# DLRM tower with a two-layer CIN: layer 2's tiles from 32 rows of x1 by 4 rolled fields, one set of rolled tiles for both layers, the turns written out, PSUM outputs doubled, the gathers let run ahead

## The chip, the core and the metric

One Trainium2 chip, one NeuronCore of it. The metric is device time of one execution in microseconds (us), as the median over several runs. The engines are named as in the profile: PE (TensorE) multiplies, PEld is its weight load, DVE (VectorE) and ACT (ScalarE) work on tiles, POOL (GpSimd) gathers, SP (SyncE) issues most of the DMAs.

## What is computed

The input is 512 samples. For each of 32 fields, a row of 64 numbers is looked up in the field's table. On these 32 x 64 numbers h0 of a sample two layers work, all in fp32:

```python
e = stack([tbl_f[ids[:, f]] for f in range(32)], axis=1)          # (512, 32, 64)
def cin(h, h0, W, b):                                             # every row of h times every row of h0
    Wr = W.reshape(W.shape[0], h.shape[1], h0.shape[1])
    return relu(einsum('bhd,bmd,ohm->bod', h, h0, Wr) + b[None, :, None])
x1 = cin(e, e, W1, b1)                                            # 128 rows out; rows 0..63 go on
x2 = cin(x1[:, :64], e, W2, b2)                                   # 64 x 32 products in, 128 rows out
z = concat([x1[:, 64:], x2], axis=1).sum(axis=-1)                 # (512, 192)
h = relu(concat([z, dense_ctx], axis=1) @ W_top1 + b_top1)
y = relu(h @ W_top2 + b_top2) @ W_top3                            # (512, 1)
```

## The kernel before

The work is cut into 32 **units** of 16 samples (U = 32); a unit's numbers are 1024 columns (16 samples x 64). A **tile** is 128 rows of products of two rows, 128 x 1024 in fp32; PE multiplies each tile with a 128 x 128 weight block into PSUM, in two matmuls of 512 columns for each pass.

Data's way. POOL gathers a unit's table rows (4 indirect DMAs, line 191) into one of two buffers and stores them twice into a DRAM scratch called rows (line 199), so that field f + shift can be read without wrapping. SP loads tiles from rows: rep (each field four times), roll (four tiles of the fields shifted by 0..15), x_sides (four small loads for the pairs 16 fields apart), and for layer 2 hb (four tiles, each of 8 fields repeated 16 times). It also copies rows of x1 from SBUF to SBUF into xa (four tiles, each of 16 rows of x1 repeated 8 times; lines 249 to 251). One such load or copy is 512 KB; the four x_sides are 512 KB together.

Layer 1 of unit u, L1(u) below: DVE forms feat1 = rep x roll, two tiles in an instruction (line 331: pair 0, then feat_x from x_sides, then pair 1), and splits feat_x with ACT's help (line 312). PE multiplies the four tiles and feat_x (lines 487 and 495). ACT drains the sum from PSUM with relu into x1, 16 small instructions (line 409).

Layer 2, L2(u): DVE forms feat2 = xa x hb for 16 tiles, again two in an instruction, **pairs 0 to 7** (line 357), into a ring of 8 tiles. Nine tiles are multiplied whole in fp32. Seven are split: ACT rounds them (part, line 403), DVE forms the remainder (rest, line 308; four such instructions, **rest 0 to 3**, one of half width), and PE makes three fp32r passes for such a tile. ACT drains x2 in 16 instructions, in place.

The order is written out by hand for each engine, with semaphores. DVE and PE go L1(0), L1(1), L2(0), L1(2), L2(1) and so on; from unit 1 on the turns are hardware loops whose waits are held in registers. There is one PSUM tile of two banks for x1 and one for x2, so PE waits for ACT's drain before it starts the next sum. SP paces the loads for L1(t+2) behind DVE's steps of L1(t+1) and the loads for L2(t+1) behind those of L2(t). The head (three small layers) runs at the end, its first layer for 480 samples before L2(31).

Of the kernel before, what the change touches and what calls it, by code (L numbers as in the profile page):

```python
# [12 lines left out]
P = 128  # L32
BANK = 512
B, F, D = 512, 32, 64
NC = 2
# [6 lines left out]
A_ARR, B_ARR = 4, 4  # L42
HG, MG = 64 // A_ARR, F // B_ARR
T2 = A_ARR * B_ARR
L1T = 1 + T1
PER = L1T + T2
FAR = "far"


FORM1 = ((0, 1), (FAR,), (2, 3))  # L50
MULT1 = (0, 1, 2, FAR, 3)
STEPS = len(FORM1) + T2 // 2
RING = 8

SPLIT = ((4, 5), (7,), (10, 11), (12, 13))
RESTS = (4, 5, 6, 7)
GRING = 2
HI = 1 + len(SPLIT)
# [6 lines left out]

# [3 lines left out]
def build(nc, ids, offs, table, w1a, w1b, w1x, minus, b1, w2, b2, wt1z1, wt1z2, bt1, wt2, bt2, wt3, ctxT, out):  # L69
    rows = nc.dram_tensor("rows", (U, 2 * F, N), F32, kind="Internal").ap()  # L70

    def fields(offset, dims):

        return bass.AP(rows.tensor, offset * N, [[2 * F * N, U]] + [[s * N, n] for s, n in dims] + [[1, N]])

    rep_src = fields(0, [(1, F), (0, Q)])
    roll_src = [fields(4 * t, [(1, F), (1, Q)]) for t in range(T1)]
    x_src = [[bass.AP(rows.tensor, side * XF * N + c * BANK, [[2 * F * N, U], [N, XF], [0, XC], [1, BANK]])
              for c in range(NC)] for side in range(2)]
    b_src = [fields(MG * j, [(0, HG), (1, MG)]) for j in range(B_ARR)]  # L80

    store_dst = [bass.AP(rows.tensor, copy * F * N, [[2 * F * N, U], [NG * D, Q], [N, F], [1, NG * D]]) for copy in range(2)]

    ctx = ExitStack()
    with ctx:
# [12 lines left out]
        idx_now = sb("idx_now", [P, 2, NG], I32)  # L98
        gathered = [sb(f"gathered{g}", [P, NG * D]) for g in range(2)]
# [535 lines left out]
```

## Time and profile before

| what | value |
|---|---|
| median of 3 runs | 1119.67 us (1119.22 to 1120.98) |
| the profiled execution | 1120.74 us, span 1119.1 us |
| PE busy | 1072.4 us, 96% of the span |
| DVE busy | 1002.8 us, 90% |
| ACT busy | 556.9 us, 50% |
| POOL busy | 344.8 us, 31%, all in the first 18 of 40 slices |
| DMA | 250.56 MB; the queue that SP fills takes 80.6% of the 16 DMA engines' span |

The span is the time from the first to the last instruction in the profiled execution. Busy time of PE is modelled at its ends, so it doesn't say how well PE is used; the chain of work in order of time, and the idle time before groups, do.

### The profile page before, as it was taken

Reading aid. Unit: us, or ns where it says so; the run is one execution under the profiler, and the core shown is the slowest. Engines: PE = TensorE matmul, PEld = TensorE weight load, DVE = VectorE, ACT = ScalarE, POOL = GpSimd, SP = SyncE. Lnnn points to the kernel's source line nnn. Section 1 sums busy time; section 2 is a strip of 40 time slices with the busy share of each in tenths; the row PEclk is TensorE's granted clock in tenths of the full one; section 3 lists DMA queues with packets and bytes.
Section 4 is the critical chain, followed back from the end, with each engine's and each line's share of the span. In section 5 each row is a group of like instructions: output and inputs, shape, how many; then the busy total and the mean of one; then the engine's idle time right before and its main releaser. Section 6 shows DMA issues by size and latency. Waiting matters only on the chain.

```text
span 1119.1 us, 13364 instructions
## 1 busy us (share of the span) xinstructions
PE 1072.4 (96%) x3144; PEld 584.2 (52%) x3144; DVE 1002.8 (90%) x519; ACT 556.9 (50%) x2285; POOL 344.8 (31%) x227
## 2 busy tenths in 40 slices
PE   0689999999999999999999999999999999999999
PEld 0254555555555555555555555555555555555555
DVE  2487999999999999999999999999999999999973
ACT  0245544456554545655454565545456554545634
POOL 5565877676667776650000000000000000000000
PEclk9899999999999999999999999999999999999999
DMA  6999899989999999998988888898888899888430
GB/s 183 269 292 263 239 249 241 259 234 250 256 260 246 246 246 241 250 261 233 259 202 215 221 213 230 236 249 206 213 215 222 229 239 249 204 213 217 110 98 1
DMA packets 85634, 250.56 MB, mean 224 GB/s; under 512 B 18857, under 2 KB 19369, under 8 KB 85498
## 3 DMA queue, kind: packets, MB, share of 16 engines
q1 hardware_dynamic: 72570, 238.01, 80.6%
q0 software_dynamic: 13024, 12.43, 4.7%
q8 instruction: 3, 0.05, 0.0%
q14 instruction: 5, 0.04, 0.0%
q10 hardware_dynamic: 32, 0.03, 0.0%
HBM read 174.82 MB, written 8.39 MB: 164 GB/s over the span
## 4 chain that ended last, share of the span: by engine, by line
PE 91%; DMA 4%; DVE 2%; SPq 1%; issue 1%; ACT 1%; POOL 0%; DVEq 0%; ACTq 0%; POOLq 0%
PE x_ps L487 88%; DMA hb<-rows 1%; DMA xa<-x 1%; PE x_ps L495 1%; DMA roll<-rows 1%; DVE feat L357 1%; PE x_ps L561 1%; ACT x L409 1%; DVE rest L308 1%; SPq L247 0%; DMA rows<-gathered 0%; PE head_ps L552 0%; PE head_ps L551 0%; SPq L241 0%; POOL gathered L191 0%
## 5 line engine op out<-in xcount | busy, mean ns | idle before, releaser
L487 PE MATMUL x_ps<-feat,w_sb 128*128 128x512 f32 x1664 | 742.9, 597 | 38.1 <-DVE feat L331 38.1
L357 DVE TENSOR_TENSOR feat<-xa,hb 128x2048 f32<-128x2048 f32 x256 | 577.6, 2284 | 59.0 <-PE x_ps L487 43.5
L487 PEld LDWEIGHTS x_ps<-feat,w_sb 128*128 128x128 f32 x1664 | 314.5, 191 | 393.7 <-issue 357.5
L403 ACT ACTIVATE part<-feat 128x2048 fp32r<-128x2048 f32 (+1 forms) x128 | 221.1, 1727 | 130.4 <-DVE feat L357 129.0
L191 POOL DMA_INDIRECT gathered<-in_table,idx_now x128 | 267.1, 2087 | 56.1 <-issue 30.5
L308 DVE TENSOR_TENSOR rest<-feat,part 128x2048 fp32r<-128x2048 f32 (+1 forms) x128 | 258.1, 2016 | 2.5 <-ACT part L403 2.5
L409 ACT ACTIVATE x<-x_ps,b_sb 128x64 f32<-128x64 f32 x512 | 153.4, 346 | 101.5 <-PE x_ps L487 82.3
L487 PE MATMUL x_ps<-part,w_part 128*128 128x512 f32 x448 | 178.8, 480 | 3.6 <-ACT part L403 3.5
L409 ACT ACTIVATE x_ps<-x_ps,b_sb 128x64 f32<-128x64 f32 x512 | 149.9, 322 | 64.8 <-PE x_ps L487 64.8
L331 DVE TENSOR_TENSOR feat<-rep,roll 128x2048 f32<-128x2048 f32 x64 | 146.1, 2282 | 25.9 <-DMA roll<-rows 16.2
L487 PE MATMUL x_ps<-part,w_rest 128*128 128x512 f32 x448 | 141.0, 396 | 0.0
L392 ACT ACTIVATE part_x<-feat_x 128x512 fp32r<-128x512 f32 x32 | 20.2, 630 | 224.8 <-DVE feat_x L331 224.8
L487 PE MATMUL x_ps<-rest,w_part 128*128 128x512 f32 x448 | 126.1, 398 | 2.5 <-DVE rest L308 2.5
L409 ACT ACTIVATION_READ_ACCUMULATOR x_ps<-x_ps,b_sb 128x1 f32 x512 | 124.1, 242 | 0.0
L409 ACT ACTIVATION_READ_ACCUMULATOR x<-x_ps,b_sb 128x1 f32 x512 | 123.0, 240 | 0.0
L487 PEld LDWEIGHTS x_ps<-part,w_part 128*128 128x128 f32 x448 | 84.5, 189 | 61.7 <-issue 38.0
L487 PEld LDWEIGHTS x_ps<-rest,w_part 128*128 128x128 f32 x448 | 84.5, 189 | 23.4 <-DVE rest L308 3.2
L487 PEld LDWEIGHTS x_ps<-part,w_rest 128*128 128x128 f32 x448 | 84.5, 189 | 20.1
L199 POOL DMA_DIRECT2D rows<-gathered x62 | 44.0, 714 | 64.6 <-DMA gathered<-in_table,idx_now 58.2
L187 POOL COPY idx_now<-idx 128x4 int32 (+1 forms) x32 | 33.1, 1034 | 27.9 <-DMA rows<-gathered 27.8
L312 DVE SCALAR_TENSOR_TENSOR split_x<-part_x,minus_sb,feat_x 128x512 fp32r<-128x512 f32 x32 | 23.8, 742 | 0.0
L331 DVE TENSOR_TENSOR feat_x<-x_sides 128x512 f32<-128x512 f32 x32 | 21.8, 682 | 1.1 <-DMA x_sides<-rows 1.1
(26 smaller groups left out, 80.8 us busy)
## 6 DMA issues: line engine op xcount, KB each, us to landing
roll<-rows SPq DMA_DIRECT2D x128, 512.0 KB, 8.5
hb<-rows SPq DMA_DIRECT2D x128, 512.0 KB, 7.5
xa<-x SPq DMA_DIRECT2D x128, 512.0 KB, 6.5
rep<-rows SPq DMA_DIRECT2D x32, 512.0 KB, 7.9
x_sides<-rows SPq DMA_DIRECT2D x128, 128.0 KB, 7.5
rows<-gathered POOLq DMA_DIRECT2D x62, 128.0 KB, 7.1
gathered<-in_table,idx_now POOLq DMA_INDIRECT x128, 7.8
w_sb<-in_w SPq DMA_DIRECT2D x1, 1024.0 KB, 5.6
```

The lines of the kernel that those rows point to most:

```text
L187: nc.gpsimd.tensor_copy(idx_now[:, g], idx[:, bass.ds(u * NG, NG)]).then_inc(s_idx_now, 1)
L191: pool.indirect_dma_start(gathered[g][:, n * D:(n + 1) * D], None, table, bass.IndirectOffsetOnAxis(ap=idx_now[:, g, n:n + 1], axis=0)).th ...
L199: pool.dma_start(dst[pair * 2 + g], gathered[g][:]).then_inc(s_store[g], 16)
L308: nc.vector.tensor_tensor(dst, value, rounded.bitcast(F32), ALU.subtract).then_inc(s_rest, 1)
L312: return nc.vector.scalar_tensor_tensor(dst, rounded.bitcast(F32), minus_sb[:, column:column + 1], value, ALU.mult, ALU.add)
L331: nc.vector.tensor_tensor(out, a, b, ALU.mult).then_inc(s_feat, 1)
L357: nc.vector.tensor_tensor(feat2[:, slot:slot + 2, :], xa[i][:].unsqueeze(1).to_broadcast([P, 2, N]), hb[:, j:j + 2, :], ALU.mult).then_inc ...
L392: nc.scalar.activation(part_x[:], feat_x[:], ACT.Copy).then_inc(s_part, 1)
L403: nc.scalar.activation(part[:, k % GRING, 0:n, :], feat2[:, q % RING:q % RING + n, :], ACT.Copy).then_inc(s_part, 1)
L409: last = nc.scalar.activation(dst[:, b * D:(b + 1) * D], src[:, b * D:(b + 1) * D], ACT.Relu, bias=bias[:], accum_out=sums[:, b:b + 1])
L487: last = nc.tensor.matmul(ps[:, c * BANK:(c + 1) * BANK], w, x[:, c * BANK:(c + 1) * BANK], start=start, stop=stop)
L495: last = nc.tensor.matmul(ps[:, c * BANK:(c + 1) * BANK], w1x_split[held], split_x[held], start=start, stop=stop)
```

## The change

- Layer 2's 16 tiles are now 2 sets of x1 rows (32 rows, each four times) by 8 rolled tiles (each of 4 fields for every row). The eight rolled tiles of a unit are loaded once: the first four also serve layer 1. rep is called same, hb is gone, and xa has two tiles instead of four. roll has two sets of eight tiles.
- The split groups of tiles stand earlier: (2, 3), (5,), (10, 11), (12, 13) instead of (4, 5), (7,), (10, 11), (12, 13).
- x1 and x2 have two PSUM tiles each, used in turn. The head's PSUM tiles lie in them.
- All turns are written out; no loops and no registers. The sums of x1 and x2 go straight to z1 and z2, without a copy.
- POOL gathers into four buffers straight from idx; it issues the gather of unit u before it stores unit u - 1, and waits only for the store of unit u - 4. A store writes 128 KB in one piece.
- SP loads the tiles of L1(1) only when both pairs of L1(0) are formed, then the other four rolled tiles of unit 0, then xa.
- In a turn ACT now does: feat_x, the first half of x2's drain, part 0, part 1, the second half, all of x1's drain, part 2, part 3.

```diff
-A_ARR, B_ARR = 4, 4
-HG, MG = 64 // A_ARR, F // B_ARR
+A_ARR, B_ARR = 2, F // Q
+HG = 64 // A_ARR
...
-SPLIT = ((4, 5), (7,), (10, 11), (12, 13))
-RESTS = (4, 5, 6, 7)
+SPLIT = ((2, 3), (5,), (10, 11), (12, 13))
+RESTS = (2, 3, 6, 7)
...
-    store_dst = [bass.AP(rows.tensor, copy * F * N, [[2 * F * N, U], [NG * D, Q], [N, F], [1, NG * D]]) for copy in range(2)]
+    def field_rows(unit, first, step):
+        return bass.AP(rows.tensor, (unit * 2 * F + first) * N, [[N, F], [step * N, Q], [1, N]])
...
+    def store_dst(unit, copy):
+        return bass.AP(rows.tensor, (unit * 2 + copy) * F * N, [[NG * D, P], [1, NG * D]])
...
-        rep = sb("rep", [P, N])
-        roll = sb("roll", [P, T1, N])
+        same = sb("same", [P, N])
+        roll = sb("roll", [P, BS, B_ARR, N])
         x_sides = sb("x_sides", [P, 2, BANK])
-        hb = sb("hb", [P, B_ARR, N])
-        xa = [sb(f"xa{i}", [P, N]) for i in range(A_ARR)]
+        xa = sb("xa", [P, A_ARR, N])
...
+        x1_ps = pb("x1_ps", [P, 2, N])
+        x2_ps = pb("x2_ps", [P, 2, N])
...
+            gather(0)
+            gather(1)
+            for u in range(2, U):
+                gather(u)
+                store(u - 1)
+            store(U - 1)
...
+            def load_roll(u, j):
+                if u >= BS:
+                    sp.wait_ge(s_pair2, pair2(u - BS, (T2 - B_ARR + j) // 2))
+                sp.dma_start(roll[:, u % BS, j, :], field_rows(u, Q * j, 1)).then_inc(s_roll[u % BS][j], 16)
...
+            def load_xa(u, i):
+                if u >= 1:
+                    sp.wait_ge(s_pair2, pair2(u - 1, ((i + 1) * B_ARR - 1) // 2))
+                src = x1[i:i + (HG - 1) * HSTEP + 1:HSTEP]
+                sp.dma_start(xa[:, i, :], src.unsqueeze(1).to_broadcast([HG, Q, N])).then_inc(s_xa[i], 16)
+
+            def load_layer1(u):
+                if u >= 1:
+                    sp.wait_ge(s_pair1, u * 2)
+                load_same(u)
+                load_roll(u, 0)
+                load_roll(u, 1)
+                if u >= 1:
+                    sp.wait_ge(s_far, u)
+                load_sides(u)
+                load_roll(u, 2)
+                load_roll(u, 3)
...
+            for t in range(U - 1):
+                sp.wait_ge(s_x1, t + 2)
+                load_xa(t + 1, 0)
+                if t + 2 < U:
+                    stored(t + 2)
+                    load_layer1(t + 2)
...
+                load_xa(t + 1, 1)
+                if t + 2 < U:
+                    load_layer2(t + 2)
...
+                round_far(t + 1)
+                if t >= 1:
+                    drain2(t - 1, first)
+                round_part(t, 0)
+                round_part(t, 1)
+                if t >= 1:
+                    drain2(t - 1, second)
+                drain1(t + 1, range(UB))
+                round_part(t, 2)
+                round_part(t, 3)
```

On SP, at the program's start: what it issues from the loads of unit 0 to the first copy of x1. Before (rep, roll and x_sides serve layer 1, hb and xa layer 2; a name in brackets is the semaphore waited for):

```order
L227 DMA rep<-rows 128x1x1024 [waits s_store_first]
L244 DMA roll<-rows 128x1x1024 x2
L241 DMA x_sides<-rows 64x1x512 x4
L244 DMA roll<-rows 128x1x1024 x2
L247 DMA hb<-rows 128x1x1024 x2
L244 DMA roll<-rows 128x1x1024 [waits s_store1,s_feat]
L244 DMA roll<-rows 128x1x1024
L241 DMA x_sides<-rows 64x1x512 [waits s_feat]
L241 DMA x_sides<-rows 64x1x512 x3
L236 DMA rep<-rows 128x1x1024 [waits s_feat]
L244 DMA roll<-rows 128x1x1024 x2
L251 DMA xa0<-x1 128x1x1024 [waits s_x1]
```

The same place now:

```order
L190 DMA same<-rows 128x1x1024 [waits s_store_first]
L195 DMA roll<-rows 128x1x1024 x2
L200 DMA x_sides<-rows 64x1x512 x4
L195 DMA roll<-rows 128x1x1024 x2
L190 DMA same<-rows 128x1x1024 [waits s_pair1,s_store1]
L195 DMA roll<-rows 128x1x1024 x2
L200 DMA x_sides<-rows 64x1x512 [waits s_far]
L200 DMA x_sides<-rows 64x1x512 x3
L195 DMA roll<-rows 128x1x1024 x6
L206 DMA xa<-x1 128x1x1024 [waits s_x1]
```

The loads of unit 1 have moved behind one wait for both pairs of unit 0 (s_pair1); two hb loads ahead of the first xa are gone, and four more rolled tiles (of the row with x6) stand there in their place.

On ACT, in one turn of the steady part: part_x is feat_x rounded, x2_ps and x1_ps are drained, part is the rounding of the split groups. Before (one turn of its loop):

```order
L392 ACTIVATE part_x<-feat_x 128x512
L439 REGISTER_ALU
L430 ISA
L409 ACTIVATE x2_ps,z2_now<-x2_ps,b2_sb 128x64 x16
L416 ISA
L416 ACTIVATE z2<-z2_now 128x16
L421 ISA
L425 REGISTER_ALU
L409 ACTIVATE x1,z1_now<-x1_ps,b1_sb 128x64 x8
L397 REGISTER_ALU
L402 REGISTER_ALU
L403 ACTIVATE part<-feat2 128x2048
```

The same turn now:

```order
L352 ACTIVATE part_x<-feat_x 128x512
L380 ACTIVATE x2_ps,z2<-x2_ps,b2_sb 128x64 x8
L362 ACTIVATE part<-feat2 128x2048
L362 ACTIVATE part<-feat2 128x1024
L380 ACTIVATE x2_ps,z2<-x2_ps,b2_sb 128x64 x8
L371 ACTIVATE x1,z1<-x1_ps,b1_sb 128x64 x16
L362 ACTIVATE part<-feat2 128x2048 x2
```

Two of the four roundings now stand ahead of x1's drain, which before began before the first of them.

## Rows read from the trace of the kernel before

**Rows 1.** The page, parts 1 and 5: busy time by engine; a costly group, mean in ns.
```profile
PE 1072.4 (96%) x3144; PEld 584.2 (52%) x3144; DVE 1002.8 (90%) x519; ACT 556.9 (50%) x2285; POOL 344.8 (31%) x227
...
L403 ACT ACTIVATE part<-feat 128x2048 fp32r<-128x2048 f32 (+1 forms) x128 | 221.1, 1727 | 130.4 <-DVE feat L357 129.0
```

**Rows 2.** The chain that ended last, in order of time: start us, us, what.
```profile
12.38 4.41 DMA rows<-gathered
...
23.10 10.86 DMA roll<-rows
...
40.77 4.84 ACT x L409 x32
...
128.98 0.43 PE x_ps L495 x2
...
1045.12 0.43 PE x_ps L495 x2
1045.56 27.15 PE x_ps L487 x82
...
1079.15 25.23 PE x_ps L487 x78
```

**Rows 3.** PE in order of time near the start: start us, us, instructions, idle before.
```profile
47.66 7.47 PE L487 MATMUL x_ps<-feat,w_sb 128*128 128x512 f32 x12 [6.93 <-DVE feat L331]
...
55.50 8.85 PE L487 MATMUL x_ps<-feat,w_sb 128*128 128x512 f32 x20
```

**Rows 4.** DVE in order of time near the start.
```profile
34.06 2.29 DVE L331 TENSOR_TENSOR feat<-rep,roll 128x2048 f32<-128x2048 f32 x1 [4.27 <-DMA roll<-rows]
...
72.19 1.22 DVE L308 TENSOR_TENSOR rest<-feat,part 128x1024 fp32r<-128x1024 f32 x1
...
79.93 2.28 DVE L308 TENSOR_TENSOR rest<-feat,part 128x2048 fp32r<-128x2048 f32 x1
82.13 2.28 DVE L331 TENSOR_TENSOR feat<-rep,roll 128x2048 f32<-128x2048 f32 x1
...
84.94 2.28 DVE L331 TENSOR_TENSOR feat<-rep,roll 128x2048 f32<-128x2048 f32 x1
87.14 0.74 DVE L312 SCALAR_TENSOR_TENSOR split_x<-part_x,minus_sb,feat_x 128x512 fp32r<-128x512 f32 x1
```

**Rows 5.** Busy time by stretch: stretch, us, busy by engine, PEclk, DMA share, GB/s.
```profile
107.00:490.00 383.00, 382.95 (x1126) 209.56 (x1127) 366.39 (x189) 198.75 (x818) 280.64 (x165) 1.00 0.95 248
490.00:1045.00 555.00, 555.00 (x1629) 303.17 (x1627) 527.68 (x273) 292.08 (x1207) 2.36 (x4) 1.00 0.86 224
12.00:17.00 5.00, 0.00 (x0) 0.00 (x0) 1.84 (x1) 0.00 (x0) 4.09 (x4) 1.00 0.25 72
```

**Rows 6.** DMA issues in the first 20 us: KB each, us to landing.
```profile
rep<-rows SPq DMA_DIRECT2D x1, 512.0 KB, 3.9
...
w1x_sb<-in_w1x SPq DMA_DIRECT2D x1, 128.0 KB, 2.8
```

**Rows 7.** Tile roll, issues from 37.0 to 38.5 us: ns min/median/max, first and last start.
```profile
L244 SPq DMA_DIRECT2D roll<-rows x2: 607/610/613, 37.0 to 37.7; - x2
...
DMA to landing us min/median/max: 9.8/10.8/11.8
```

**Rows 8.** Tile xa, issues from 530.9 to 531.9 us.
```profile
L251 SPq DMA_DIRECT2D xa<-x x2: 585/585/585, 531.0 to 531.7; - x2
...
DMA to landing us min/median/max: 4.5/5.5/6.5
```

**Rows 9.** Tile roll, issues from 546.0 to 552.6 us (no gathers any more).
```profile
L244 SPq DMA_DIRECT2D roll<-rows x4: 538/557/560, 546.5 to 552.5; - x4
...
DMA to landing us min/median/max: 6.9/7.9/8.4
```

**Rows 10.** Tile roll, issues from 284 to 291 us (gathers running).
```profile
L244 SPq DMA_DIRECT2D roll<-rows x4: 538/557/559, 284.7 to 290.7; - x4
...
DMA to landing us min/median/max: 9.3/10.7/11.9
```

More of the change, by code:

```diff
@@ L178, in build, with stores, mult1, mult2 @@
-        end = at1(U - 1)
+        def stores(unit):
+            return (unit // GBS + (unit % GBS > 0)) * 32
+        def mult1(unit, tile):
+            return unit * len(MULT1) + MULT1.index(tile) + 1
+        def mult2(unit, q):
+            return unit * T2 + q + 1
+        def pair2(unit, p):
+            return unit * PAIRS2 + p + 1
+        def group(unit, k):
+            return unit * len(SPLIT) + k + 1
         block = ctx.enter_context(nc.Block())
@@ L270, in _, with load_layer2 @@
+            def load_layer2(u):
+                for j in range(T1, B_ARR):
+                    load_roll(u, j)
             sp.dma_start(ids_sb[:], ids).then_inc(s_ids, 16)
@@ L338, in layer2, with rolled, products1 @@
-            def layer2(unit, at, before=None):
-                def rest_of(k):
-                    q, n = SPLIT[k][0], len(SPLIT[k])
-                    form_rest(rest[:, k % GRING, 0:n, :], feat2[:, q % RING:q % RING + n, :],
-                              part[:, k % GRING, 0:n, :], at.split + k)
-                for q in range(0, T2, 2):
+            def rolled(u, j):
+                dve.wait_ge(s_roll[u % BS][j], (u // BS + 1) * 16)
+            def products1(u, n):
+                dve.wait_ge(s_same, (u + 1) * 16)
+                for j in (2 * n, 2 * n + 1):
+                    rolled(u, j)
+                if u >= 1:
+                    dve.wait_ge(s_mult1, mult1(u - 1, 2 * n + 1))
+                tiles = slice(2 * n, 2 * n + 2)
+                nc.vector.tensor_tensor(feat1[:, tiles], same[:].unsqueeze(1).to_broadcast([P, 2, N]),
+                                        roll[:, u % BS, tiles], ALU.mult).then_inc(s_pair1, 1)
@@ L406, in relu_sums, with drain1 @@
-            def relu_sums(samples, src, bias, dst, sums, done):
+                    act.wait_ge(s_mult2, mult2(u, SPLIT[k - GRING][-1]))
+                elif u >= 1:
+                    act.wait_ge(s_mult2, mult2(u - 1, SPLIT[k - GRING][-1]))
+                nc.scalar.activation(part[:, k % GRING, 0:n, :], feat2[:, slot:slot + n, :], ACT.Copy).then_inc(s_part, 1)
+            def drain1(u, samples):
+                act.wait_ge(s_mult1, (u + 1) * len(MULT1))
+                if u >= 1:
+                    for i in range(A_ARR):
+                        act.wait_ge(s_xa[i], u * 16)
@@ L414, in keep @@
-            def keep(sums, kept, unit, read, done):
-                act.wait_ge(read, unit + 1)
-                nc.scalar.activation(kept[:, bass.ds(unit * UB, UB)], sums[:], ACT.Copy).then_inc(done, 1)
-            def drain1(samples, unit, at, first=False):
-                if 0 in samples:
-                    act.wait_ge(s_tile, at.tile + L1T)
-                    if not first:
-                        act.wait_ge(s_z1, unit)
-                        for i in range(A_ARR):
-                            act.wait_ge(s_xa[i], unit * 16)
-                relu_sums(samples, x2_ps if first else x1_ps, b1_sb, x1, z1_now, s_x1)
@@ L571, in top3 @@
                 last.then_inc(s_y_ps, 1)
+            pe.wait_ge(s_w1_ready, 4)
+            layer1(0)
+            layer1(1)
+            pe.wait_ge(s_w2_rest, 1)
+            for t in range(U - 1):
+                if t >= 1:
+                    layer1(t + 1)
+                layer2(t)
             pe.wait_ge(s_head, 16 * HEAD_LOADS)
             pe.wait_ge(s_ctx, 16)
+            pe.wait_ge(s_x1, U)
             top1(0, U - 2)
-            layer2(U - 1, end)
+            layer2(U - 1)
             top2(0)
```

466 lines of the change are left out of this document (192 added, 274 removed).

## The prediction, made before the changed kernel ran

> **What bounds the kernel now.** I read the page first: PE is busy 96% of the span, DVE 90%, ACT 50% [rows 1]. Then the chain of waits, to see whether PE is ever kept waiting. From 128.98 to 1045.12 us it shows 28 turns of PE work with nothing between the pieces: 916.14 / 28 = 32.72 us per unit [rows 2], at full granted clock [rows 5]. In these turns DVE has slack: 527.68 us busy in 555 are 95.1%, so 31.1 us of work per 32.72 us turn, 1.6 us free [rows 5]. The change gives PE the same matmuls, so 32.72 us per unit is a floor, and what can be won lies at the start and the end.
>
> How much is lost there? L2(31) takes 25.23 us of PE, so L1 takes 32.72 - 25.23 = 7.49. L2(30) ends at 1045.56 + 27.15 = 1072.71 [rows 2]. Until then PE had 32 x 7.49 + 31 x 25.23 = 1021.8 us to do, so **50.9 us** were lost, all before 107 us, since from there PE is busy without a break [rows 5]. The end (the head, then L2(31), then the rest of the head) keeps its work and order; I let it cost the same, as PE runs through L2(31) without a gap.
>
> **The start, step by step.** Chain now: first store of gathered rows, loads for L1(0), DVE's pair 1, loads for L1(1), the four other rolled tiles, first xa, L2(0).
>
> 1. The first store. Before, its second half takes 4.41 us, 12.38 to 16.79 [rows 2], while the DMA engines are busy 0.25 and move 72 GB/s [rows 5]: as if 4 of 16 worked. Another 128 KB load lands 2.8 us after its issue [rows 6]. The stores are now one piece of 128 rows; I take 2.8 instead of 4.41, 1.6 us less (bounds: nothing, and 1.6): 15.2 us. The Trainium skill, DMA: Bandwidth & Descriptors, section on why a DMA increments its semaphore by 16, says that the slowest dimension of the two access patterns sets how many engines work; the old pattern's is 4, the new one's 128. By that rule the 1.6 us are won, without it none.
> 2. Loads for L1(0). They land at 33.97 [rows 2], 17.2 us after the store. Two hb loads no longer follow them, but gathers come denser; I keep 17.2 (bounds 15 and 18.5): 32.4. Pair 1 is then formed in 2.3 [rows 4]: 34.7.
> 3. Only now (s_pair1) SP issues the loads for L1(1). On an idle queue 512 KB land 3.9 us after the issue [rows 6]: 38.6.
> 4. Nine more 512 KB transfers stand before xa: five for L1(1), four rolled tiles for L2(0). Their pace: from 33.97 to 37.7 + 11.8 = 49.5 [rows 2, 7] eight landed, 1.94 each, two of them hb. Late in the kernel, with no gathers, four rolls with rep and x_sides among them land from 546.5 + 6.9 to 552.5 + 8.4, five in 7.5 us, 1.50 each [rows 9]. I take 1.85, near the startup's own, as hb is gone (bounds 1.50 and 1.94): 55.3.
> 5. xa. Two before land at 531.0 + 4.5 and 531.7 + 6.5, 2.7 us apart [rows 8], slower than rolls. No row shows a copy of 32 rows four times instead of 16 rows eight times; bounds 1.5 (as a roll) and 2.7. I take 2.0: the first xa lands at **57.3**. The Trainium skill, SBUF — State Buffer, section on the DMA port swizzle, gives a map by which x1 rows 8 apart sit behind 8 of 16 ports and rows 4 apart behind all 16; by it an xa would come down to a roll's pace, and this one would land 0.5 us sooner.
> 6. L2(0). One DVE instruction follows another after 2.20 us (79.93, 82.13), the half rest takes 1.2 [rows 4]. Pair 0 is there at 59.5. PE's work before it is 2 x 7.49 = 15.0, and after the gap PE is slow at first: 12 fp32 matmuls took 7.47 us after an idle 6.93, where 20 take 8.85 later [rows 3], 2.2 us more. Lost: 59.5 - 15.0 + 2.2 = 46.7. A second bound is rest 3: 57.3 + 8 x 2.20 + 3 x 2.20 + 1.2 = 82.7. PE's work before it is 15.0 + 25.23 less what stands after it: four fp32r matmuls (25.23 holds 36 fp32 passes of 8.85 / 20 = 0.44 and 42 fp32r, so 0.22 each) and eight fp32, 4.4 in all. Lost: 82.7 - 35.8 = **46.9**.
>
> So 50.9 - 46.9 = 4.0 us are won at the start.
>
> **The steady part.** Removed per unit: four hb, two xa, and four rolled tiles added: two transfers of 512 KB fewer out of 14. DVE and ACT do the same products, rounds and drains; the z copies and loop registers that go stood on engines with free time. The second PSUM tiles remove waits that PE never had. All this is worth nothing while PE is saturated.
>
> What can cost is a ring of waits that the new order closes: x1(t+1) drained, then xa, same, two rolls, x_sides, two rolls (seven transfers), pair 1 of L1(t+2), split, pairs 0 to 2 of L2(t+1), part 1, half of x2's drain, x1's drain. From the rows: 2.2 + 0.7 + 3 x 2.2 [rows 4], 1.2 for the half-width rounding (the mean of both widths is 1.7 [rows 1]), 2.4 and 4.8 (half of 4.84, and 4.84 [rows 2]): 17.9 us. The seven transfers: 4.5 [rows 8] and six at 1.50 [rows 9], 13.5, when no gathers run: 31.4, under 32.72, so hidden. With gathers the rolls come 1.72 apart (284.7 + 9.3 to 290.7 + 11.9, five in 8.6 [rows 10]): 14.8, and 32.7 in all, just on the edge. The gathers now come denser: POOL had 280.6 us of work from 107 to 490 [rows 5], and unpaced it is done by about 390 at the latest. That is 383 / 281 = 1.37 times as dense: 1.50 + 0.22 x 1.37 = 1.80, ring 33.2; a shorter xa (0.7 less) brings it to 32.5. I put 0.8 us on this phase, between nothing and 0.5 x 8.6 turns = 4.
>
> **Sum.** 1119.1 - 4.0 + 0.8 = 1115.9 us of span. The profiled execution lasted 1120.74, 1.64 more than its span, and is itself 1.07 above the median of the runs, 1119.67. I forecast 1119.67 - 3.2 = **1116.5 us**.
>
> **Rivals.**
>
> *A, the forecast* (chance 0.48): 1116.5, its own range 1113 to 1119.
>
> *B, the gathers stretch the ring* (0.15), the one on the other side. Place: SP's queue between x1's drain and L1(t+2), while POOL runs. It decides once the seven transfers take more than 32.72 - 17.9 = 14.8 us. If xa keeps its pace and the denser gathers add twice what they add now (0.45 on 1.50), they take 4.5 + 6 x 1.95 = 16.2, the ring 34.1, and 1.4 us x 8.6 turns less DVE's first 1.6 give 10 us: 1126. For it: the edge is already reached in the rows. Against: the DMA engines are busy 0.95 in that stretch now, with 14 transfers per unit where 12 remain [rows 5].
>
> *C, the start wins nothing* (0.20). At 2.3 us for each of the nine transfers xa lands at 61.3, the loss is 50.9 and the time 1119.7 to 1120.5. For it: four rolled tiles stand ahead of the first xa, and L1(1)'s loads wait for pair 1 with the queue empty. Against: the pace of 1.94 was measured with hb among them.
>
> *D, the start wins more* (0.13): loads for L1(0) in 15 us, the nine at 1.50 and xa at 1.5: 2.2 + 3.2 + 0.5 sooner, so some 6 more: 1110.5.
>
> *E, the turns get longer everywhere* (0.04): the ring without gathers is over 32.72, or written-out code comes late to an engine. 1 us a turn is 30 us: 1147. The rows have 1.3 us to spare on the ring and say nothing of code. As for the loops: the turns follow without a gap [rows 2], so removing them wins nothing.
>
> **How the numbers follow.** A measurement of this kernel can tell about 0.2%, 2.2 us: faster is below 1117.4, slower above 1121.9. Of A some 0.35 lie below 1117.4 and 0.13 between; D is faster; C is mostly the same (0.17); B and E and the rest of C are slower. Faster 0.48, same 0.31, slower 0.21. The range from 1111 to 1124 leaves out E, the far end of B and the far half of D, less than 2 in 10 in all.
>
> **What would show it.** Right: the first roll issues near 15 us; the first xa lands near 57; PE's last stall lies before about 90 us and from there the turns are 32.72; POOL is done before 390. Wrong: DVE waiting for roll, same or x_sides each turn while POOL runs (B); the first xa after 61 (C) or before 54 (D); a turn over 32.72 after POOL's end (E); an unchanged 4.4 us for the first store (step 1).

## The result, and the profile after

The changed kernel takes **1109.51 us** (median of 4 runs, 1108.58 to 1111.01), where the kernel before took 1119.45 (4 runs beside it). The ratio is 0.9908, with a 95% interval of 0.9886 to 0.993: faster by 8 to 13 us, where 3.2 were forecast and 1111 was the low end of the range. The profiled execution is the fastest of the four: 1108.58 us, span 1106.8.

The page of the changed kernel, busy time by engine and the median landing of xa (answers to [rows 1] and [rows 8]):

```profile
PE 1071.3 (97%) x3144; PEld 584.0 (53%) x3144; DVE 1004.0 (91%) x519; ACT 549.6 (50%) x2221; POOL 288.2 (26%) x195
...
xa<-x SPq DMA_DIRECT2D x64, 512.0 KB, 3.4
```

PE, DVE and ACT work as long as before (POOL 57 us less, far from the chain of waits). So the time came out of waits. The chain of waits of the changed kernel (start us, us, what; answers to [rows 2]):

```profile
10.80 2.02 DMA rows<-gathered
...
14.12 6.71 DMA roll<-rows
...
33.04 4.84 ACT x L371 x32
37.90 10.80 DMA xa<-x
...
74.21 9.78 PE x_ps L431 x24
...
84.43 32.30 PE x_ps L431 x94
...
1033.31 27.13 PE x_ps L431 x82
...
1066.88 25.24 PE x_ps L431 x78
```

From 74.21 us on PE works without a stop, where before its last stall ended at 107.05 (2.46 us of waiting for a rest, in the rows of DVE and PE further down). L2(30) ends at 1033.31 + 27.13 = 1060.44, 12.3 us sooner than before, and from there to the end of the span it is 46.4 us in both (1106.8 - 1060.44; 1119.1 - 1072.71). By stretch (as [rows 5]), PE's busy time is the whole stretch whether POOL works (to 300 us, the last bit to 329) or not:

```profile
107.00:300.00 193.00, 193.00 (x563) 104.68 (x563) 183.64 (x96) 101.91 (x414) 171.68 (x107) 1.00 0.65 227
...
490.00:1030.00 540.00, 540.00 (x1587) 295.69 (x1586) 517.19 (x266) 276.48 (x1121) 0.00 (x0) 1.00 0.55 196
```

So all 12.3 us between the two profiles lie in the first 107. (The medians are 9.9 us apart: this profile of the changed kernel is its fastest run, and that of the kernel before lies above its median.) DVE in order of time shows where (after; answers to [rows 4]; L280 is layer 1, L321 layer 2, L305 a rest):

```profile
26.32 2.29 DVE L280 TENSOR_TENSOR feat<-same,roll 128x2048 f32<-128x2048 f32 x1 [2.47 <-DMA roll<-rows]
...
41.93 2.29 DVE L280 TENSOR_TENSOR feat<-same,roll 128x2048 f32<-128x2048 f32 x1 [2.35 <-DMA roll<-rows]
...
44.14 0.75 DVE L267 SCALAR_TENSOR_TENSOR split_x<-part_x,minus_sb,feat_x 128x512 fp32r<-128x512 f32 x1
48.72 6.70 DVE L321 TENSOR_TENSOR feat<-xa,roll 128x2048 f32<-128x2048 f32 x3 [3.83 <-DMA xa<-x]
...
71.88 2.28 DVE L305 TENSOR_TENSOR rest<-feat,part 128x2048 fp32r<-128x2048 f32 x1
74.08 2.28 DVE L280 TENSOR_TENSOR feat<-same,roll 128x2048 f32<-128x2048 f32 x1
```

And the same engine before, rows that were not shown above, and PE's last stall:

```profile
49.60 2.29 DVE L331 TENSOR_TENSOR feat<-rep,roll 128x2048 f32<-128x2048 f32 x1 [1.40 <-issue]
51.81 0.75 DVE L312 SCALAR_TENSOR_TENSOR split_x<-part_x,minus_sb,feat_x 128x512 fp32r<-128x512 f32 x1
52.47 2.28 DVE L357 TENSOR_TENSOR feat<-xa,hb 128x2048 f32<-128x2048 f32 x1
56.35 6.70 DVE L357 TENSOR_TENSOR feat<-xa,hb 128x2048 f32<-128x2048 f32 x3 [1.60 <-DMA hb<-rows]
...
67.78 2.29 DVE L308 TENSOR_TENSOR rest<-feat,part 128x2048 fp32r<-128x2048 f32 x1 [2.53 <-ACT part L403]
...
91.16 2.29 DVE L357 TENSOR_TENSOR feat<-xa,hb 128x2048 f32<-128x2048 f32 x1 [3.27 <-DMA hb<-rows]
...
95.90 8.90 DVE L357 TENSOR_TENSOR feat<-xa,hb 128x2048 f32<-128x2048 f32 x4 [2.45 <-DMA hb<-rows]
...
107.05 1.20 PE L487 MATMUL x_ps<-rest,w_part 128*128 128x512 f32 x4 [2.46 <-DVE rest L308]
```

Three pieces add up to the 12.3:

- L2(0) begins at 48.72 instead of 52.47: **3.75**. Before, DVE came to it straight from layer 1, and the first xa had landed at 51.5 (issued at 45.63, 5.9 us), so L1(1) was what held it. Now L1(1) is through at 44.9, 7.7 us sooner, and DVE then loses 3.83 of that to a wait for xa, which stands behind four more rolled tiles.
- From there to pair 0 of L1(2) DVE takes 25.36 us (74.08 - 48.72) where it took 29.66 (82.13 [rows 4] - 52.47): **4.3**. Its waits for hb (1.60) and for ACT's rounding (2.53) are gone. The second hung on ACT's old order, as the chain of waits of the kernel before shows: half of x1's drain stood ahead of the first rounding, and waited for the last xa copy of unit 0.
- The rest, 12.3 - 3.75 - 4.3 = **4.25**, lies in the turn after, where DVE waited 3.27 and 2.45 us for hb before.

That chain, ahead of rest 0:

```profile
50.43 12.95 DMA xa<-x
63.48 2.47 ACT x L409 x16
65.95 1.81 ACT part L403
67.78 2.29 DVE rest L308
```

### The profile page after: what moved, and what is told of

Same layout as the page of the kernel before. It is cut to its first block, busy times and chain, and to the rows that moved or that the text cites. A ratio compares the mean times of both kernels' runs of the same rounds, so it can differ in the third digit from the quotient of the medians.

```text
span 1106.8 us, 10379 instructions
## 1 busy us (share of the span) xinstructions
PE 1071.3 (97%) x3144; PEld 584.0 (53%) x3144; DVE 1004.0 (91%) x519; ACT 549.6 (50%) x2221; POOL 288.2 (26%) x195
## 4 chain that ended last, share of the span: by engine, by line
PE 94%; DVE 2%; DMA 2%; issue 1%; ACT 0%; POOL 0%; SPq 0%; DVEq 0%
PE x_ps L431 91%; DVE feat L321 1%; PE x_ps L438 1%; DMA xa<-x 1%; PE x_ps L490 1%; DVE rest L305 1%; DMA roll<-rows 1%; ACT x L371 0%; PE x_ps L481 0%; PE x_ps L480 0%; POOL gathered L164 0%; DMA gathered<-in_table,idx 0%; DVE feat L280 0%; DMA offs_sb<-in_offs 0%; DMA rows<-gathered 0%
## 5 line engine op out<-in xcount | busy, mean ns | idle before, releaser
L321 DVE TENSOR_TENSOR feat<-xa,roll 128x2048 f32<-128x2048 f32 x256 | 578.2, 2285 | 34.4 <-PE x_ps L431 30.5
L362 ACT ACTIVATE part<-feat 128x2048 fp32r<-128x2048 f32 (+1 forms) x128 | 217.2, 1698 | 174.0 <-DVE feat L321 174.0
L305 DVE TENSOR_TENSOR rest<-feat,part 128x2048 fp32r<-128x2048 f32 (+1 forms) x128 | 258.1, 2017 | 4.7 <-ACT part L362 4.7
L164 POOL DMA_INDIRECT gathered<-in_table,idx x128 | 252.3, 1971 | 38.9 <-issue 38.7
L280 DVE TENSOR_TENSOR feat<-same,roll 128x2048 f32<-128x2048 f32 x64 | 146.3, 2285 | 33.7 <-DMA roll<-rows 33.7
L371 ACT ACTIVATION_READ_ACCUMULATOR x<-x_ps,b_sb 128x1 f32 x512 | 142.8, 290 | 0.0
L380 ACT ACTIVATION_READ_ACCUMULATOR x_ps<-x_ps,b_sb 128x1 f32 x512 | 111.2, 217 | 0.0
L172 POOL DMA_DIRECT2D rows<-gathered x62 | 35.3, 575 | 4.4 <-DMA gathered<-in_table,idx 4.4
L438 PEld LDWEIGHTS x_ps<-split_x,w1x_split 64*128 64x128 f32 x64 | 6.0, 183 | 24.2 <-issue 24.2
```

The source lines that it names most:

```text
L164: pool.indirect_dma_start(gathered[:, g, n * D:(n + 1) * D], None, table, bass.IndirectOffsetOnAxis(ap=idx[:, u * NG + n:u * NG + n + 1], ...
L172: pool.dma_start(store_dst(u, copy), gathered[:, g]).then_inc(s_store[g], 16)
L280: nc.vector.tensor_tensor(feat1[:, tiles], same[:].unsqueeze(1).to_broadcast([P, 2, N]), roll[:, u % BS, tiles], ALU.mult).then_inc(s_pair ...
L305: nc.vector.tensor_tensor(rest[:, k % GRING, 0:n, :], feat2[:, slot:slot + n, :], part[:, k % GRING, 0:n, :].bitcast(F32), ALU.subtract).t ...
L321: nc.vector.tensor_tensor(feat2[:, slot:slot + 2, :], xa[:, i, :].unsqueeze(1).to_broadcast([P, 2, N]), roll[:, u % BS, j:j + 2, :], ALU.m ...
L362: nc.scalar.activation(part[:, k % GRING, 0:n, :], feat2[:, slot:slot + n, :], ACT.Copy).then_inc(s_part, 1)
```

## Experiments

Ratios are to the kernel before, run beside it on the same chip. The changed kernel itself stands at 0.9908 and, run again, 0.9923; 0.001 is 1.1 us.

### Where the sooner start comes from

**The stores in the old shape again**

```diff
-[[NG * D, P], [1, NG * D]]
+[[NG * D, Q], [N, F], [1, NG * D]]      # and ids, offs in the old order of partitions
```

> The changed kernel with one part undone: the stores of gathered rows have their old shape again (4 groups of 32 rows; the gathered rows lie in the partitions in the old order). Theory S: the shape of the stores made the start shorter, in two ways. The first store takes 4.4 us again instead of 2.0 [before 4.41, after 2.02], and the stores of units 1 to 3, which lie among the loads of L1(0), slow these loads from 13.4 us after the store back towards 17.2. First xa 6.2 us later (from 48.7 to about 55), time about 1115.5. Rival: only the first store itself counts, the loads got faster because the two hb loads are gone. First xa 2.4 later, time about 1112. In both the turns after 80 us stay at 32.72 us, unless the slow stores stretch the ring while POOL runs.

Measured: 1115.63 us, 0.9954 (0.9937 to 0.9971). The first store takes 4.14 us, and the first xa lands at 54.1. But the loads of L1(0) don't get slower: DVE's pair 1 starts 13.8 us after the store, against 13.5. So the first half of theory S holds and the second fails; the rest of the loss is in the later loads (the first of L1(1) takes 5.6 us instead of 4.5, the nine behind it 1.74 each instead of 1.58), and profiles of equal code differ by as much (below).

**The new stores alone, in the kernel before**

```diff
-[[2 * F * N, U], [NG * D, Q], [N, F], [1, NG * D]]
+[[2 * F * N, U], [NG * D, P], [1, NG * D]]      # and ids, offs in the new order
```

> The kernel before with one part done alone: the gathered rows lie field by field in the partitions and a store writes its 128 KB in one piece. Theory S: the first store lands 2.4 us sooner and the loads of L1(0) land some 13.4 us after it instead of 17.2: pair 1 of L1(0) 6 us sooner, time about 1113.5. Rival (hb loads slow L1(0)): 2.4 us only, the loads still take 17, time about 1117.

Measured: 1113.87 us, 0.9944 (0.9926 to 0.9963). This one edit alone gives the kernel before some 6 us, as theory S said: pair 1 of L1(0) starts 5.7 us sooner (28.35), with loads that take 14.7 us after the store. Its chain of waits, the second half of the first store:

```profile
11.86 1.80 DMA rows<-gathered
```

It is issued at 11.86 where the changed kernel issues it at 10.80: there the gathers start 1.0 us sooner, since no copy of the indices stands ahead of them. The prediction had no term for that. The DMA engines while the second half of the first store is under way, are busy 0.28 of the time in the kernel before and 0.47 in the changed one (columns as in [rows 5], the last but one):

```profile
12.38:16.79 4.41, 0.00 (x0) 0.00 (x0) 1.46 (x1) 0.00 (x0) 3.53 (x3) 1.00 0.28 80
...
10.80:12.80 2.00, 0.00 (x0) 0.00 (x0) 0.64 (x1) 0.00 (x0) 1.70 (x2) 1.00 0.47 148
```

**The old shape for the first store only**

```diff
+dims = [[NG * D, P]] if unit else [[NG * D, Q], [N, F]]      # unit 0's rows in the old places
```

> The changed kernel with the old shape (4 groups of 32 rows) for the store of unit 0 alone, by old places of that unit's rows; the index sum is made in two instructions for it (0.3 us at most). With all stores in the old shape the changed kernel took 1115.63 us, by the ratios to the kernel before 5.1 us more than the change. Theory S2: less than half of that is the first store itself, the rest comes from the later stores that lie among the loads of L1(0) and L1(1). First store 4.2 us instead of 2.0, but the nine transfers at 1.58 us again (1.74 with all stores old), time 1111.5 to 1112.5. Rival: the first store alone makes all of it, 1115.

Measured: 1114.30 us, 0.9945 (0.9924 to 0.9966). In this profile the store takes 4.26 us and the loads are issued at 15.42 instead of 12.84. By the ratios it costs 2.5 to 4.1 us, as much as the 2.6 in the trace or a little more; the nine transfers take 1.87 each here, not the 1.58 of theory S2. Theory S2's time was too low and the rival's too high; the intervals don't tell how much of the difference to all old stores (1 us) is real.

**The hb loads behind the loads of L1(1), in the kernel before**

```diff
-load_b(0, 0); load_b(0, 1)
 load_layer1(1, 0, 1, start)
+load_b(0, 0); load_b(0, 1)
```

> The kernel before with the two hb loads moved behind the loads of L1(1). Theory H: hb (8 rows read 16 times each), queued right behind the loads of L1(0), is why these landed 17.2 us after the store before and only 13.4 to 15.2 in the changed kernel. Then they land about 14 us after the store here, x1(0) is drained some 3 us sooner, and the time is 1117 to 1118. Rival: the loads take 17 again (old stores and gathers make them slow), or they differ as much from run to run, and the time stays at that of before, 1120.

Measured: 1121.61 us, 1.0007 (0.9982 to 1.0032). Pair 1 of L1(0) starts at 30.72, 14.3 us after the store (16.46) instead of 17.3. So the loads did come sooner, as theory H said, but the time is the rival's, and nothing was won: DVE then waits 3.89 for xa, and 2.23, 4.17 and 3.35 for hb.

**The kernel before and the changed kernel, once more.** One profile each had carried the argument.

> The kernel before, unchanged, for a second profile. Theory K: what the first profile shows is the rule. DVE waits for hb once in L2(0) and twice in L2(1), 5 to 9 us together, and about 2.5 us for the first rounding of L2(0); the last roll of L1(0) lands 16 to 17.5 us after the store. Rival: the first profile was a slow start; the loads land 14 to 15 us after the store and the waits for hb are under 3 us together.

> The changed kernel, unchanged, for a second profile. Theory V: the first profile (1108.58, the fastest of four runs) caught a quick start: the nine transfers at 1.58 us each and the loads of L1(0) at 13.4 us, where the two profiles with the same code up to there show 1.73 and 1.82, and 13.6 and 15.2. Here the nine take 1.7 to 1.8 each, the first xa lands at 49 to 51.5, the time is 1109 to 1111. Rival: 1.58 and 48.7 again.

The kernel before (1119.39 us) starts pair 1 of L1(0) at 32.94, 16.0 us after the store, and DVE waits for hb again, 2.12 and 2.36 us in the first two turns, 1.44 for the rounding, 2.63 for hb in the third. Theory K holds in the main: the waits for hb come in each of the first three turns, 7.1 us together. The changed kernel (1110.98, 0.9923, 0.9901 to 0.9945) shows this chain:

```profile
11.01 1.88 DMA rows<-gathered
...
33.92 4.85 ACT x L371 x32
38.79 12.11 DMA xa<-x
```

Theory V holds: the first profile was a quick start. Six profiles run the same code up to the first xa, or nearly: the two of the changed kernel, and those of gathers paced (whose gathers are held from unit 4 on), one PSUM tile, next rows and ACT's old order below. In them DVE's pair 1 starts 13.5, 13.6, 14.3, 13.8, 15.3 and 14.4 us after the store, the nine transfers take 1.58, 1.78, 1.64, 1.73, 1.82 and 1.77 each, and xa lands at 48.7, 50.9, 49.8, 49.7, 51.7 and 50.7, in the mean 50.2.

### Where x1's rows lie, and how long the ring is

```diff
-HSTEP = Q
+HSTEP = 1
-src = x1[i:i + (HG - 1) * HSTEP + 1:HSTEP]
+src = x1[i * HG:(i + 1) * HG]
```

> The changed kernel, but an xa copy reads 32 x1 rows that lie next to each other instead of 4 apart (x1's rows are put in another order by the weights; the bytes are the same). Theory P: the place of the source rows sets the pace of xa. The first two xa land about 2.65 us apart as before instead of 1.64, an xa on an idle queue takes 4.5 us instead of 3.4, the first one lands 1.1 us later, time about 1 us more; the turns keep 32.72 us, since DVE has 1.4 us to spare, perhaps less while POOL runs. By the map of the Trainium skill (SBUF — State Buffer, section Door 1: The DMA port swizzle) 32 rows next to each other lie behind 8 of 16 ports, as rows 8 apart did; by that rule theory P holds. Rival: xa got faster because each row is now written 4 times instead of 8; then nothing changes, 1109.5.

Measured: 1196.42 us, 1.0686 (1.0662 to 1.071). The first xa of a steady turn (tile xa, issues from 525 to 532 us):

```profile
L206 SPq DMA_DIRECT2D xa<-x x1: 548/548/548, 529.4 to 529.4; - x1
...
DMA to landing us min/median/max: 6.2/6.2/6.2
```

And what PE waited for over the whole program (us, times, longest):

```profile
PE x_ps L431 <- DVE feat L280: 65.5, 52, 24.9
```

The place of the source rows does set the pace: 6.2 us from issue to landing, where the changed kernel shows 3.4 at the same place of a turn (issue at 517.7) and the kernel before 4.5 [rows 8]. The sign agrees with the map of the Trainium skill (SBUF — State Buffer, Door 1: The DMA port swizzle); the size doesn't, as by the map these rows and rows 8 apart both lie behind 8 ports. What neither theory saw is the price, 87 us, 2.9 for each of 30 turns: PE now waits for DVE's layer 1 in most turns (24.9 of the 65.5 us are the program's start). A slow xa also holds up the loads behind it. The ring, by the issue of two xa copies and the landing of the last of the seven transfers of the prediction, in this run:

```profile
529.41 0.55 SPq L206 DMA_DIRECT2D xa<-x  x1
538.53 8.36 DMA roll<-rows
564.85 0.55 SPq L206 DMA_DIRECT2D xa<-x  x1
```

And that last transfer in the changed kernel, the later of two, where the xa is issued at 517.73:

```profile
L195 SPq DMA_DIRECT2D roll<-rows x2: 596/599/602, 523.1 to 523.7; - x2
...
DMA to landing us min/median/max: 6.2/6.5/6.8
```

So the seven take 17.5 us here (529.41 to 546.89) and 12.8 in the changed kernel (517.73 to 530.5; 12.9 in the mean of 22 turns without gathers): 4.7 more, of which the turn, 35.44 us, passes on 2.7. The other part of the ring, from that landing to the next xa, is 18.0 us, where the prediction's sum has 17.9. **The ring of waits of the prediction exists. The changed kernel, with 12.8 + 18.0 = 30.8 us, has some 2 us to spare on it when no gathers run**, by an estimate from these two turns (32.72 - 30.8); the prediction had 1.3.

### The parts "worth nothing"

**One PSUM tile for x2**

```diff
-ps = x2_ps[:, u % 2]
-if u >= 2: pe.wait_ge(s_x2, u - 1)
+ps = x2_ps[:, 1]
+if u >= 1: pe.wait_ge(s_x2, u)
```

> The changed kernel with one PSUM tile for x2 instead of two in turn; PE waits before L2(t) until x2(t-1) is drained, as in the kernel before. Theory O: the prediction's sentence that the second PSUM tile removes a wait that PE never had holds for the old order of ACT, not for the new one. Now the second half of x2's drain stands behind part 1 and ends at 512.7 us in a turn in which PE is through with L1 at 511.7, so PE waits 1.0 us each turn, and DVE, which waits for PE's ring, does not make it good: turns of 33.7 us, 29 of them, time about 1139. Rival (the prediction's sentence): nothing changes, 1109.5.

Measured: 1164.26 us, 1.0398. What PE waited for:

```profile
PE x_ps L431 <- ACT x_ps L380: 44.0, 31, 4.4
```

**ACT's old order**

```diff
-drain2(t - 1, first); round_part(t, 0); round_part(t, 1); drain2(t - 1, second); drain1(t + 1, range(UB))
+drain2(t - 1, range(UB)); drain1(t + 1, first); round_part(t, 0); drain1(t + 1, second); round_part(t, 1)
```

> The changed kernel with ACT's old order in a turn: all of x2's drain, half of x1's drain, part 0, the other half, parts 1 to 3. The split groups stay where they are now, (2, 3) and (5,) first. Theory A: with the groups this early the old order can't serve them. PE is through with L1 at about 511.7 us in a turn and wants part 0 after two tiles, at 514.6 to 515; half a drain (2.4) and the rounding (1.9) from 511.7 end at 516. PE waits 1 us or more each turn, the first wait for part is 2.5 us again as before, and the time is 1140 or more. Rival (the prediction's words, the same rounds and drains are worth nothing while PE is saturated): 1110.

Measured: 1189.43 us, 1.061. What PE and DVE waited for:

```profile
PE x_ps L430 <- ACT part L362: 28.1, 31, 0.9
...
DVE rest L305 <- ACT part L362: 129.4, 31, 4.3
```

Both theories hold, and both sizes were set too low (25 us too low for the first, 50 for the second): the wait comes every turn. In the second run DVE waits 4.2 us a turn, more than the 1.6 it has free. So without either part the new tiling would be far slower than the kernel before. What the two would win in the kernel before was not run: in its steady turns PE has no wait for them to remove, but at the start ACT's order cost it the 2.53 us above. A second PSUM tile for x1 was not tested by itself.

**Two more loads in every turn**

```diff
 load_layer1(t + 2)
+load_spare(t + 1, t + 2)      # two loads of 448 KB into a tile that nobody reads; also behind load_layer1(0)
```

> The changed kernel with two more loads (448 KB each, into a tile that nobody reads) in every turn, where the hb loads would stand: behind the loads of L1(0), and in each turn between the loads of L1(t+2) and the second xa. Theory T: the two transfers fewer were worth something at the start, where PE is not saturated: first xa about 2.5 us later, rolled tiles and second xa late in the first two turns, DVE waits of 2 to 4 us there, time 1113 to 1115; the turns from 110 us on stay at 32.72 us. Rival: only the two ahead of the first xa count, or none, and the time is 1110 to 1112.

Measured: 1110.52 us, 0.9905 (0.9874 to 0.9936). The rival holds: 14 transfers a turn instead of 12 cost nothing that the runs can tell. So bytes alone don't make hb's loads late; that hb's place in the order of waits does is not shown, as these two loads read other rows than hb did and nobody waits for them.

**Gathers paced, one unit a turn**

```diff
+if u >= GBS:
+    pool.wait_ge(s_x1, u - GBS + 1)
```

> The changed kernel with POOL's gathers paced: from unit 4 on gather(u) waits until x1(u-4) is drained, so one gather and one store each turn over the whole span instead of all in the first 300 us. Theory N: the unpaced gathers neither win nor cost anything in the turns, as PE runs there without a break either way; DVE's waits for roll get shorter in the first 300 us, the time stays within 1 us of the changed kernel (1109.5). Rival (case B of the prediction in small): the dense gathers do hold up the start, from 38 to 75 us, and pacing them brings 1 to 3 us.

Measured: 1110.27 us, 0.9911 (0.9884 to 0.9938). Theory N holds: no difference. In the changed kernel itself, while POOL runs, the seven transfers of the ring take 14.0 to 16.1 us a turn (eight turns from 60 to 300 us, mean 14.8), and DVE waits for rolled tiles 8.6 us in all from 110 to 300, but PE doesn't wait.

### A faster version

**The first xa ahead of rolled tiles 4 to 7**

```diff
-load_layer2(0)
 sp.wait_ge(s_x1, 1)
 load_xa(0, 0)
+load_layer2(0)
 load_xa(0, 1)
```

> The changed kernel with SP's order changed at the start alone: the first xa is issued as soon as x1 is drained (37.9 us), ahead of the rolled tiles 4 to 7 of unit 0, which follow it; the second xa comes after them. Theory X: the time is set by when the first xa lands, through DVE's chain in L2(0). It lands at about 43 instead of 48.7, DVE starts pair 0 right behind split_x of L1(1) at 44.9 instead of 48.72, PE's last stall ends 3.8 us sooner, time about 1105.7. Rival: the rolled tiles 4 to 7 are now the late ones; DVE waits for them at pair 2 for as long as it waited for xa, and the time stays at 1109.5.

Measured: 1106.77 us, 0.9875 (0.9858 to 0.9891). Its xa lands at 46.4, not 43, since the loads ahead of it end only at 45.1 in this profile. Now DVE goes from layer 1 into L2(0) without a wait, and has none for the rolled tiles at pair 2 (three pairs in one row), so the rival falls:

```profile
47.50 0.75 DVE L267 SCALAR_TENSOR_TENSOR split_x<-part_x,minus_sb,feat_x 128x512 fp32r<-128x512 f32 x1
48.16 6.69 DVE L321 TENSOR_TENSOR feat<-xa,roll 128x2048 f32<-128x2048 f32 x3
```

**Unit 1's loads without the wait for s_pair1**

```diff
 load_layer1(0)
+load_roll(0, 4); load_roll(0, 5)
 stored(1)
-load_layer1(1)
+load_roll(1, 0); load_roll(1, 1)
+sp.wait_ge(s_far, 1); load_sides(1)
+sp.wait_ge(s_pair1, 2); load_same(1); load_roll(1, 2); load_roll(1, 3)
 sp.wait_ge(s_x1, 1)
-load_xa(0, 0); load_layer2(0); load_xa(0, 1)
+load_xa(0, 0); load_roll(0, 6); load_roll(0, 7); load_xa(0, 1)
```

> The changed kernel with SP's order at the start changed further: behind the loads of L1(0) two of the other rolled tiles of unit 0, then, as soon as unit 1 is stored, rolled tiles 0 and 1, x_sides, same, rolled tiles 2 and 3 of unit 1 without the wait for both pairs of L1(0) (only same and x_sides still wait for the step that reads the old ones), then the first xa, rolled tiles 6 and 7, the second xa. Theory X2: the idle queue between the last roll of L1(0) (26.2) and the first landing for L1(1) (33.2) is what holds the start back now. Pair 1 of L1(1) formed by about 41 instead of 44.2, first xa at about 43, DVE's L2(0) from 43.5 instead of 48.7 (48.2 with xa first alone), time about 1104.5. Rival: the transfers are the bound, the sum of them is the same and the time stays at that of xa first, 1106.8.

Measured: 1104.66 us, 0.9867 (0.9842 to 0.9892), as theory X2 said, though the interval holds the rival's 1106.8 too. Pair 1 of L1(1) starts at 40.46, the first xa lands at 42.0.

**And the gathers of units 2 and 3 later**

```diff
 gather(0); gather(1)
+store(1)
+pool.wait_ge(s_x1, 1)
+gather(2)
-for u in range(2, U):
+for u in range(3, U):
```

> The kernel with the early loads, and POOL stores unit 1 before it gathers unit 2, whose gather waits until x1(0) is drained (about 37). Theory G: the unpaced gathers of units 2 and 3 take DMA time from the loads of L1(0) and L1(1). L1(0) lands 12 us or less after the first store instead of 13.4 to 15.2, L1(1) sooner by as much and more, DVE's L2(0) from about 40, time about 1102. Rival: gathers cost the loads nothing, as many bytes in small rows as they are; then as the kernel with the early loads, 1104.5.

Measured: **1103.30 us**, 0.9852 (0.9826 to 0.9878). In its profile the loads come sooner (pair 1 of L1(0) at 25.92, 13.0 us after the store, not 12; of L1(1) at 37.63), and what holds L2(0) is the drain of x1 and xa behind it:

```profile
39.83 0.74 DVE L280 SCALAR_TENSOR_TENSOR split_x<-part_x,minus_sb,feat_x 128x512 fp32r<-128x512 f32 x1
42.36 6.74 DVE L334 TENSOR_TENSOR feat<-xa,roll 128x2048 f32<-128x2048 f32 x3 [1.79 <-DMA xa<-x]
```

The time lies between theory and rival, its interval covers both. This version, with the edits of the two before it, is 6 us faster than the changed kernel.

**PE kept busy before L1(0)**

```diff
+pe.wait_ge(s_store_first, 32)
+for n in range(9):
+    nc.tensor.matmul(x2_ps[:, 0, 0:BANK], w1_sb[:, n % T1, :], warm, start=True, stop=True)
 layer1(0)
```

> The kernel with the gathers later, and two edits more. PE multiplies 9 times into a PSUM tile that L2(0) clears later, from the first store's landing (12.9) on, so that its granted clock is at the upper level when L1(0) comes; and rolled tiles 4 and 5 of unit 0 go behind the loads of L1(1). Theory W: with xa at 42.3 the chain is pair 1 of L1(0), PE slow after its idle time (12 matmuls in 7.7 us instead of 5.3), x1's drain 4.84, xa 3.4. Warm, PE ends L1(0) by about 32.2 instead of 34.1, the first xa lands at about 40.4, time about 1101.4. Rival: DVE's L1(1), not xa, is then the last, or the warm-up costs what it brings: 1103.3.

Measured: 1103.61 us, 0.9845 (0.9791 to 0.9898). The interval holds both times, but the trace decides against theory W: L1(0) ends at 34.3 and the first xa lands at 42.3, as without the warm-up. Its premise wasn't met either, as the clock did not stay up. Stretches of its profile, the warm-up and then L1(0) (columns as in [rows 5]):

```profile
12.90:22.50 9.60, 9.48 (x18) 3.98 (x18) 0.01 (x1) 0.00 (x0) 2.10 (x3) 1.00 0.86 261
...
24.84:26.25 1.41, 1.41 (x4) 0.69 (x5) 0.56 (x1) 0.76 (x1) 0.00 (x0) 1.00 0.49 151
26.30:29.65 3.35, 3.35 (x6) 1.29 (x5) 2.70 (x2) 1.10 (x2) 0.00 (x0) 0.50 0.97 361
```

After 9.5 us of extra work, 2.4 us of idle time and 1.4 us of work the granted clock falls to the lower of the two levels, 1.2 GHz, and stays there from 26.3 to 29.7. PE has no pause in L1(0): the first product of its third tile starts at 30.07, 0.8 us after pair 1 is formed (26.95 + 2.29), so the clock held it here, by 0.8 us. In the run with the gathers later and no warm-up it starts at 29.81, 1.6 us after pair 1 (25.92 + 2.29). There the column shows 1.00 all the way, but the program's first products come at half the pace, as they do in the changed kernel (there the first four start 0.86 to 0.98 us apart, later ones 0.43):

```profile
23.40 5.27 PE x_ps L431 x8
28.67 1.98 PE x_ps L431 x4
```

Eight take 5.27 us, where eight at the pace of [rows 3] (20 in 8.85) take 3.5; pair 1 was formed at 28.6, just before the second row. So a 1.00 in that column doesn't show that PE was at its upper level there. What L1(0) at the upper level throughout would bring stays open.

## Why the prediction was wrong, step by step

The direction, the place and the form of the sum were right: everything is won before 107 us, the turns stay at 32.72 us (1033.31 - 84.43 is 29 turns), the end costs the same, and DVE's chain from the first xa to rest 3 sets PE's last stall. What was wrong is the size of terms. With the measured landing of xa, 48.7 us, the prediction's own formula gives 48.7 + 25.4 = 74.1 for rest 3; PE's last stall ends at 74.21. **What failed is the landing of the first xa: 57.3 forecast, 48.7 to 51.7 measured.** Four terms carry it, the first, second, fourth and fifth below, and all four err to the same side; the first two, up to pair 1 of L1(0), are the greater part:

1. *The first store, 2.8 us, landing at 15.2.* It takes 2.0 and lands at 12.8, 2.4 us sooner than forecast. Of the 4.0 us against before, 2.4 are the shape (4.41 to 2.02) and 1.0 the gathers that start sooner; the rest is the shorter issue of the two halves (0.37 us apart instead of 0.8). The Trainium skill's rule (DMA: Bandwidth & Descriptors, why a DMA increments its semaphore by 16) points the right way: while the second half is under way the DMA engines are busy 0.47, where it was 0.28.
2. *The loads of L1(0): "I keep 17.2 (bounds 15 and 18.5)".* This is the largest miss: 13.5 to 15.3 us, in the mean 14.2. The 17.2 had been kept from one profile of the kernel before. In the kernel before they took 17.3 and 16.0 in two profiles, 14.3 with hb moved away and 14.7 with the new stores; with the old stores and no hb 13.8. Either alone seems to bring most of it back, by one profile each; why the two together are slow the runs don't settle.
3. *The first load of L1(1), 3.9 us*: 3.7 to 4.6. Right.
4. *Nine transfers at 1.85*: 1.58 to 1.82, in the mean 1.72, 1.2 us in sum.
5. *xa in 2.0*: 1.2 to 1.4 us behind the last rolled tile, a roll's pace, as the prediction had it by the map of the Trainium skill (SBUF — State Buffer, Door 1: The DMA port swizzle). But the first xa of the run with adjacent rows comes 1.2 us behind it too, so here the place of the rows isn't shown to be the cause; that it sets the pace is shown by the xa of a steady turn.
6. *2.2 us for slow PE after idle*: it didn't enter the deciding bound. It was read rightly: the granted clock is at 0.50 from 47.66 to 51.80 and at 1.00 behind it, and the third tile's first product starts at 53.25, after pair 1 was formed (49.60 + 2.29).

The mean of six landings, 50.2, is 7.1 us below the forecast; 1116.5 - 7.1 = 1109.4 is the measured time. So the other errors of the sum are small or cancel: the 0.8 us for the gathers in the steady part was nothing (paced gathers give the same time).

"All this is worth nothing while PE is saturated" is half right. Two transfers fewer are worth nothing that the runs can tell. But the second PSUM tile for x2 and ACT's order are what the new tiling lives on (55 and 79 us). The prediction priced them against the old kernel only.

By parts, and measured: the stores alone bring the kernel before some 6 us, and the changed kernel with the old stores is still some 5 us faster than it (0.9954). The prediction had 1.6 us for the stores. In the other 5 are the gathers that start 1.0 us sooner, the waits for hb and the first rounding; these were not separated.

The rivals. D (the start wins more, chance 0.13) is what happened, by its sign (the first xa before 54) and in part by its terms: L1(0)'s loads and xa, not the nine at 1.50, and without the store, which D left at 2.8. That its 1110.5 is so near the time is luck in part. B did not come: with the gathers running the seven transfers took 14.8 us a turn, just the limit that it names; DVE waited for rolled tiles, but PE didn't wait. E did not come either, as the ring has some 2 us to spare without gathers. C is refuted by every profile of the changed kernel.

The waits for hb and the first rounding in the first two turns (4.3 and 4.25 us of the gain) were inside the 50.9 lost us of the sum, but the prediction named none of them. The waits for hb vanish, it seems, because pairs 0 and 1 of layer 2 now use rolled tiles that layer 1 has already loaded. That is read from the two traces; a run that undoes just this was not tried.

## What to carry to other kernels

When a kernel is bound by one engine in its steady part, sum its start as a chain from the first store to the last stall, and get more than one profile before a term is taken from it: equal code here started up to 3 us apart. Bounds need more than one profile too: for three terms (the store, the loads of L1(0), xa) what was measured lay outside the bounds, or mostly so, and all to one side, which moved this sum out of its range. And price a part of a change against the new arrangement too, by the slack that the others leave it.

## What the runs showed that was not expected

- An SBUF-to-SBUF copy of 32 rows, each four times, takes 3.4 us from issue to landing with source rows 4 apart, 6.2 with adjacent ones; 16 rows 8 apart, each eight times, took 4.5 [rows 8]. In the first xa, queued behind rolled tiles, the difference doesn't show (1.2 us behind them in either case).
- A store of 128 KB whose pieces lie in 4 groups takes 4.1 to 4.5 us and its issue holds SP 0.7 us; in one piece 1.8 to 2.3 and 0.35 us.
- The first products of the program come at half the pace though the PEclk column shows 1.00: 8 in 5.27 us, where 20 take 8.85 later. With 9.5 us of multiplications and a pause of 2.4 us ahead, L1(0) starts at the full pace, and after 1.4 us the granted clock is 0.50 for 3.4 us.
